# A two-image binary convolution with group norm: statistics taken with one pair less of lead

## The edit

Statistics are taken two pairs ahead in place of three on VectorE and for ScalarE's mean; the orders written out for pairs 0 to 3 go, and the loop runs from pair 0. The packing is split at row 33 in place of 28. The matmul `sum_group(n + 1)` stands behind the second chunk of pair n, and `sum_group(n + 2)` at the end of pair n is gone. At the start the first image is loaded ahead of the weights. ScalarE scales the last pair in place of GpSimd.

```diff
--- before.py
+++ after.py
@@ -45,7 +45,7 @@
 
     GRL = [(0, 2), (2, 4), (4, 6), (6, 7)]
 
-    PKR = [(0, 28), (28, 56)]
+    PKR = [(0, 33), (33, 56)]
     PKN = len(PKR)
 
 
@@ -176,6 +176,7 @@
         affine_ready = sem("affine_ready")
         signed = [sem(f"signed{h}") for h in range(2)]
         scaled = [sem(f"scaled{h}") for h in range(2)]
+        last_scaled = [sem(f"last_scaled{h}") for h in range(2)]
         packed = sem("packed")
         sums_done = sem("sums_done")
         bot_ready = sem("bot_ready")
@@ -224,8 +225,10 @@
                 sp.wait_ge(bot_done, G * n + g + 1)
                 sp.dma_start(out_v[2 * n + 1, :, lo:hi], xt[n % NB][:, 1, lo:hi]).then_inc(stored[n % NB][1], 16)
 
+            load(0, 0)
             weights()
-            for n in range(NB):
+            load(0, 1)
+            for n in range(1, NB):
                 load(n, 0)
                 load(n, 1)
 
@@ -297,6 +300,9 @@
 
             def scale(n, h, q):
                 pool.wait_ge(signed[h], signs(n, h, len(rows(n)) - 1))
+                if h == 0 and q == 1:
+
+                    pool.wait_ge(packed, packs(n, len(rows(n)) - 1))
                 if h == 1 and q == JP - 1 and there(n + 1):
 
                     pool.wait_ge(packed, packs(n + 1, 0))
@@ -327,29 +333,14 @@
             normalization()
             parameters(0)
             spread_out(1)
-            scale(0, 1, 0)
-            scale(0, 0, 0)
-            scale(0, 0, 1)
-            spread_out(2)
-            scale(0, 1, 1)
-            parameters(1)
-            scale(1, 0, 0)
-            scale(1, 0, 1)
-            scale(1, 1, 0)
-            spread_out(3)
-            scale(1, 1, 1)
-            parameters(2)
-            for n in range(2, P):
-                if n == P - 2:
-                    parameters(n + 1)
+            for n in range(P - 1):
                 scale(n, 0, 0)
                 scale(n, 0, 1)
                 scale(n, 1, 0)
                 scale(n, 1, 1)
                 if there(n + 2):
                     spread_out(n + 2)
-                if n < P - 2:
-                    parameters(n + 1)
+                parameters(n + 1)
 
         @block.scalar
         def _(act):
@@ -359,7 +350,12 @@
             def weights():
                 act.wait_ge(w_loaded, 16)
                 act.activation(wsign.rearrange("o c t -> o (c t)"), wraw, ACT.Sign).then_inc(w_signed, 1)
+
+            def weights_sum():
+                act.wait_ge(w_signed, 1)
                 act.activation(wraw, wraw, ACT.Abs, accum_out=wsum[:, :]).then_inc(w_signed, 1)
+
+            def weights_out():
                 act.wait_ge(w_turned, 1)
                 for t in range(0, TAPS, TURNS):
                     m = min(TURNS, TAPS - t)
@@ -386,7 +382,8 @@
             def sign(n, h, p):
                 act.wait_ge(group_ready, 2 * n + h + 1)
                 if n >= 1:
-                    act.wait_ge(packed, packs(n - 1, len(rows(n - 1)) - 1))
+
+                    act.wait_ge(packed, packs(n - 1, p if n >= 2 else len(rows(n - 1)) - 1))
                 lo, hi = (0, H) if n == 0 and h == 0 else rows(n)[p]
                 act.activation(s[:, h, lo:hi, :].rearrange("c h w -> c (h w)"), xt[n % NB][:, h, lo * W:hi * W], ACT.Sign,
                                saturate=False, scale=-1.0, bias=group[n % 2][:, h, 0:1]).then_inc(signed[h], 1)
@@ -394,6 +391,14 @@
             def signs_of(n, p):
                 sign(n, 0, p)
                 sign(n, 1, p)
+
+            def scale_last(h):
+                n = P - 1
+                act.wait_ge(affine_ready, 2 * P)
+                for q in range(JP):
+                    part = xt[n % NB][:, h, q * JN:(q + 1) * JN]
+                    act.activation(part, part, ACT.Identity, saturate=False, scale=xscale[n % 2][:, h:h + 1],
+                                   bias=xbias[n % 2][:, h:h + 1]).then_inc(last_scaled[h], 1)
 
             def second(n, g):
                 lo, hi = groups(n)[g]
@@ -408,56 +413,34 @@
             act.wait_ge(const_ready, 1)
             weights()
             sign(0, 0, 0)
-            mean(1)
+            weights_out()
             sign(0, 1, 0)
             sign(0, 1, 1)
+            mean(1)
+            sign(0, 1, 2)
             squares(1)
-            sign(0, 1, 2)
-            mean(2)
-            squares(2)
+            weights_sum()
             signs_of(1, 0)
-            second(0, 0)
-            second(0, 1)
-            sign(1, 0, 1)
-            mean(3)
-            sign(1, 1, 1)
-            squares(3)
-            signs_of(2, 0)
-            second(1, 0)
-            signs_of(2, 1)
-            second(1, 1)
-            mean(4)
-            signs_of(3, 0)
-            second(2, 0)
-            squares(4)
-            signs_of(3, 1)
-            second(2, 1)
-            mean(5)
-            signs_of(4, 0)
-            for n in range(3, P):
+            for n in range(P):
                 second(n, 0)
                 if there(n + 2):
+                    mean(n + 2)
                     squares(n + 2)
+                if n == P - 1:
+                    act.wait_ge(signed[1], signs(n, 1, PKN - 1))
+                    scale_last(1)
+                for g in range(1, len(groups(n))):
+                    second(n, g)
                 if there(n + 1):
                     signs_of(n + 1, 1)
-                for g in range(1, len(groups(n))):
-                    second(n, g)
-                if there(n + 3):
-                    mean(n + 3)
+                if n == P - 2:
+                    act.wait_ge(signed[0], signs(n + 1, 0, PKN - 1))
+                    scale_last(0)
                 if there(n + 2):
                     signs_of(n + 2, 0)
 
         @block.tensor
         def _(pe):
-            pe.wait_ge(ident_ready, 1)
-            pe.wait_ge(w_signed, 1)
-            for t in range(TAPS):
-                turned = conv[:, t // TURNS, :].bitcast(BF16)[:, (t % TURNS) * O:(t % TURNS + 1) * O]
-                last = pe.transpose(turned, wsign[:, :, t], ident[:, :])
-            last.then_inc(w_turned, 1)
-            pe.wait_ge(same_ready, 1)
-            pe.wait_ge(const_ready, 2)
-
             def sum_first(h):
                 pe.wait_ge(first_spread, h + 1)
                 if h == 1:
@@ -465,6 +448,16 @@
                 pe.matmul(small[:, h * CG * 3:(h + 1) * CG * 3], same[:, :, :].rearrange("c g k -> c (g k)"),
                           spread[:, h, :, :].rearrange("c k j -> c (k j)"), start=True, stop=True)\
                     .then_inc(first_summed, 1)
+
+            pe.wait_ge(same_ready, 1)
+            sum_first(0)
+            pe.wait_ge(ident_ready, 1)
+            pe.wait_ge(w_signed, 1)
+            for t in range(TAPS):
+                turned = conv[:, t // TURNS, :].bitcast(BF16)[:, (t % TURNS) * O:(t % TURNS + 1) * O]
+                last = pe.transpose(turned, wsign[:, :, t], ident[:, :])
+            last.then_inc(w_turned, 1)
+            pe.wait_ge(const_ready, 2)
 
             def sum_group(n):
                 pe.wait_ge(spread_ready, n)
@@ -495,22 +488,20 @@
                                      start=False, stop=True, skip_group_check=True)
                 last.then_inc(top_ready, 1)
 
-            sum_first(0)
             sum_first(1)
             pe.wait_ge(w_ready, (TAPS + TURNS - 1) // TURNS)
             for n in range(P + 1):
                 if there(n):
                     sums(n, 0)
-                    if n != 2:
-                        sums(n, 1)
+                    sums(n, 1)
+                    if n >= 1 and there(n + 1):
+                        sum_group(n + 1)
                 if n == P:
                     for g in range(2, len(GRL)):
                         take_out(n - 1, g)
-                elif n >= 2:
+                elif n >= 1:
                     take_out(n - 1, 1)
                 if there(n):
-                    if n == 2:
-                        sums(n, 1)
                     sums(n, 2)
                     if n == P - 1:
                         take_out(n, 0)
@@ -518,19 +509,9 @@
                     if n == 0:
                         sum_group(1)
                     sums(n, 4)
-                    if n >= 2:
-                        take_out(n, 1 if n == P - 1 else 0)
+                    take_out(n, 1 if n == P - 1 else 0)
                     sums(n, 5)
-                    if n == 1:
-                        take_out(n, 0)
-                        sum_group(3)
                     sums(n, 6)
-                    if n == 0:
-                        take_out(0, 0)
-                        take_out(0, 1)
-                        sum_group(2)
-                if n >= 2 and there(n + 2):
-                    sum_group(n + 2)
 
         @block.vector
         def _(dve):
@@ -610,7 +591,10 @@
 
             def finish_first(n, g):
                 lo, hi = groups(n)[g]
-                dve.wait_ge(scaled[0], JP * (n + 1))
+                if n == P - 1:
```

(39 more changed lines are left out.)

## The program it belongs to

```python
# x: (64, 128, 56, 56) float32, weight: (128, 128, 3, 3), 32 groups of 4 channels
def _gn(v, G=32, eps=1e-5):
    g = v.reshape(B_, G, C_ // G, H_, W_)
    m = jnp.mean(g, axis=(2, 3, 4), keepdims=True)
    s = jnp.var(g, axis=(2, 3, 4), keepdims=True)
    return ((g - m) / jnp.sqrt(s + eps)).reshape(v.shape)

def _L0_conv_ref(x, weight, gamma, beta, bn_mean, bn_var):
    residual = x
    out = sign(x)                                              # forward value
    scale = mean(abs(weight), axis=(1, 2, 3))
    out = conv3x3(out, scale * sign(weight), padding=1)        # forward value
    inv = gamma * rsqrt(var + 1e-5)
    out = out * inv + (beta - mean * inv)
    return out + residual

x = x + _L0_conv_ref(_gn(x), ...)
```

## Baseline

| what | before |
|---|---|
| median of 2 runs | 512.1 us |
| the profiled execution, its own time | 512.04 us |
| span of its profile | 510.3 us |
| PE (TensorE matmul) busy | 481.4 us, 94% |
| DVE (VectorE) busy | 481.8 us, 94% |
| ACT (ScalarE) busy | 464.4 us, 91% |
| POOL (GpSimd) busy | 398.0 us, 78% |
| DMA | 206.55 MB, mean 405 GB/s |
| granted TensorE clock | 0.997 of full speed |

### One profiled run, no edit

The page is one execution under the profiler, slowest core; times in us unless marked ns, Lnnn a source line. Parts: engine busy times, 40 slices in busy tenths (PEclk is TensorE's granted clock), DMA queues, the critical chain, the costliest instruction groups (busy, mean ns, idle before and its releaser), DMA issues.

```text
span 510.3 us, 6846 instructions
## 1 busy us (share of the span) xinstructions
PE 481.4 (94%) x2315; PEld 406.6 (80%) x2315; DVE 481.8 (94%) x547; ACT 464.4 (91%) x325; POOL 398.0 (78%) x339
## 2 busy tenths in 40 slices
PE   0398999999999999999999999999999999999995
PEld 0387888888888888888888888888888888888873
DVE  4679999999999999999999999999999999999795
ACT  3899899999999999999999999999999999999731
POOL 1247778888988888898888889888888988888990
PEclk9999999999999999999999999999999999999998
DMA  8999998999999999999999999999999999998459
GB/s 282 432 425 424 403 350 346 398 430 429 426 431 429 426 430 422 428 426 430 428 429 426 430 427 429 429 429 427 429 428 429 429 427 428 430 428 367 193 224 360
DMA packets 20625, 206.55 MB, mean 405 GB/s; under 512 B 2800, under 2 KB 3056, under 8 KB 4976
## 3 DMA queue, kind: packets, MB, share of 16 engines
q1 hardware_dynamic: 20016, 206.12, 96.3%
q10 hardware_dynamic: 576, 0.00, 0.1%
HBM read 103.35 MB, written 102.76 MB: 404 GB/s over the span
## 4 chain that ended last, share of the span: by engine, by line
PE 86%; DVE 3%; issue 1%; ACT 0%; DVEq 0%
PE conv L485 77%; PE conv L494 8%; DVE xt L616 1%; DVE xt L624 1%; PE small L472 1%; DVE pk L608 1%; ACT bot L405 0%; DVEq L95 0%; DVEq L622 0%; DVEq L614 0%
## 5 line engine op out<-in xcount | busy, mean ns | idle before, releaser
L485 PE MATMUL conv<-pk,wT 128*128 128x448 f32 x2016 | 454.1, 380 | 5.6 <-DVE pk L608 3.3
L485 PEld LDWEIGHTS conv<-pk,wT 128*128 128x128 f32 x2016 | 378.8, 189 | 53.1 <-issue 6.4
L304 POOL TENSOR_SCALAR xt<-xt,xscale,xbias 128x1568 f32<-128x1568 f32 x128 | 217.9, 1716 | 68.9 <-DVE pk L608 63.1
L391 ACT ACTIVATE s<-xt,group 128x1568 fp8e4<-128x1568 f32 (+2 forms) x128 | 197.9, 1595 | 4.1 <-DVE group L578 3.3
L616 DVE SCALAR_TENSOR_TENSOR xt<-conv,oscale,xt 128x1792 f32<-128x1792 f32 (+1 forms) x66 | 118.3, 1794 | 5.4 <-POOL xt L304 3.5
L624 DVE SCALAR_TENSOR_TENSOR xt<-bot,oscale,xt 128x1792 f32<-128x1792 f16 (+1 forms) x66 | 119.7, 1814 | 2.7 <-POOL xt L304 2.1
L405 ACT ACTIVATE bot<-conv 128x1792 f16<-128x1792 f32 (+1 forms) x66 | 94.4, 1430 | 28.8 <-PE conv L485 28.8
L608 DVE SCALAR_TENSOR_TENSOR pk<-s 128x1568 fp32r<-128x1568 fp8e4 (+2 forms) x65 | 113.1, 1740 | 4.2 <-ACT s L391 2.8
L584 DVE BATCH_NORM_STATS2 tuples<-xt 128x6 f32<-128x448 f32 x217 | 117.0, 610 | 0.0
L383 ACT ACTIVATE junk<-xt,chan 128x3136 fp8e4<-128x3136 f32 x31 | 90.0, 2902 | 0.0
L378 ACT ACTIVATE junk<-xt 128x3136 fp8e4<-128x3136 f32 x31 | 87.1, 2811 | 0.9 <-DMA xt<-in_x_dram 0.9
(11 more groups left out here) (45 smaller groups left out, 53.5 us busy)
## 6 DMA issues: line engine op xcount, KB each, us to landing
xt<-in_x_dram SPq DMA_DIRECT2D x62, 1568.0 KB, 15.1
out_dram<-xt SPq DMA_DIRECT2D x60, 1568.0 KB, 16.5
xt<-in_x_dram SPq DMA_DIRECT2D x4, 784.0 KB, 9.1
out_dram<-xt SPq DMA_DIRECT2D x6, 448.0 KB, 4.2
out_dram<-xt SPq DMA_DIRECT2D x2, 896.0 KB, 3.8
out_dram<-xt SPq DMA_DIRECT2D x2, 672.0 KB, 3.7
xt<-in_L_conv_weight_dram SPq DMA_DIRECT2D x1, 576.0 KB, 4.7
out_dram<-xt SPq DMA_DIRECT2D x2, 224.0 KB, 3.4
```

Of the source, the lines that this page charges most:

```text
L304: pool.tensor_scalar(part, part, xscale[n % 2][:, h:h + 1], xbias[n % 2][:, h:h + 1], ALU.mult, ALU.add)\
L391: act.activation(s[:, h, lo:hi, :].rearrange("c h w -> c (h w)"), xt[n % NB][:, h, lo * W:hi * W], ACT.Sign, saturate=False, scale=-1.0, b ...
L485: last = pe.matmul(conv[:, c, 0:CHUNK], wT[:, t, :], pk[n % 2][:, c * ROWS + ky:(c + 1) * ROWS + ky, kx:kx + W], start=(t == 0), stop=(t = ...
```

## A guess before measuring

The prediction took the loop to be bound by TensorE and VectorE at once, 14.88 us a pair, with the late group sum closing a longer circle: 512.1 + 17.5 - 4 = 525.6 us, predicted as 525.5, range 517 to 534.

## On the chip

Run time went up by 3.7%.

The changed kernel takes 531.56 us (median of 2 runs, 531.29 to 531.82) against 512.1 us: a ratio of 1.037, 95% interval 1.036 to 1.039.

The account below looks back on a forecast made before the run.

Parts of the forecast that it names:

- The direction and the loop: Whole kernel slower: 0.6 us for each of about 29 pairs, 17.5 us more; slower by over 2% had chance 0.72.
- a circle of one period: In the loop: two chunks, late group sum, VectorE's group mean and work to the next first finish, 15.5 us against 14.88.
- I count 4 us: Start and end of the kernel: earlier first load, shorter ScalarE queue, ScalarE's share of the last scaling win back 4 us.
- I expect no longer circle there: ScalarE's new order in the loop, both statistics then second sums, reaches its signs at about the same moment; no added time.
- The strongest way against: In the loop, fewer GpSimd collisions shorten VectorE's instructions, the circle shrinks to 14.9 us: 507 us; within 2% had chance 0.24.

## Afterwards

### Why the prediction was right on the loop and wrong on the ends

**The direction and the loop: right.** The prediction said that the group sum, moved behind the second chunk of the following pair, closes a circle of one period with VectorE's work: 15.5 us a pair in place of 14.88, 17.5 us in all. Measured are 15.48 us in the middle of the kernel, 15.52 on average from pair 2 to pair 30, and 17.5 us over that stretch. The terms hold too: from TensorE's first chunk to the end of the group sum 4.15 us (4.32 forecast), from the group mean to the next pair's sums 11.20 us (11.17 forecast), with 0.13 us between them. With this move alone, made in the kernel before, the time went from 512.83 to 529.76 us (1.033, interval 1.031 to 1.034), with 0.74 us of standing ahead of each group mean where there had been none.

**The step that failed: "I count 4 us" won back at the ends.** They cost instead. The first sums do begin 2.8 us earlier (19.39 against 22.21 us), but those of pair 2 begin 2.2 us later than before (57.78 against 55.59), and the end gives back 0.4 us. Together that is +1.8 us for a forecast of -4: 5.8 of the 6.1 us between the forecast 525.5 and the measured 531.56. The prediction looked at what is removed from the start and not at how pair 1 runs once it goes through the loop's order. There TensorE takes pair 0's second-image sums out of the accumulator already behind the fifth chunk, and for this it stood 3.5 us until ScalarE had rounded them (35.02). The granted clock fell to 0.50 of full speed, 1.2 GHz, at about 34 us, after TensorE had stood still since 31.5, and came back at about 40 us. The 36 matmuls begun at 36.19 took 9.93 us, against 7.9 us for 36 at full clock in the kernel before. So the group sum of pair 2 came at 45.95, and VectorE stood 1.0 us for it. ScalarE's second group of second sums also came at 42.37 us and not at 37.47, but ScalarE had stood 1.6 us for TensorE ahead of it, so mean and squares standing ahead of it were not what held the start. With that take-out alone put back behind the seventh chunk the time stayed at 531.71 us; but TensorE then stood 2.35 us elsewhere, the low clock came at 39 to 42.5 us, and two packings ran into scalings of GpSimd and took 1.1 and 0.9 us longer than alone. How much of the start's loss the wait, the clock and the order each make was not isolated.

**The step that was too lightly taken: "I expect no longer circle there" of ScalarE.** In words it held, since ScalarE's circle is not longer. But it is nearly as long: second sums, mean, squares, second sums and signs in 11.2 us, 30.8 to 30.9 us over two pairs, 15.4 us a pair. With the group sum one chunk earlier and GpSimd's scalings kept off the packing the kernel still took 532.04 us; with the sum earlier and half of ScalarE's squares (the statistics of a pair's first image) left out it took 521.12.

**The main cause, outright.** The change closes two circles of waits that are nearly equally long (15.48 and 15.4 us a pair), each of which holds the loop near 15.5 us a pair instead of the 14.88 at which TensorE and VectorE were both full. One runs over the late group sum (alone, in the kernel before: 529.76 us), one over ScalarE, where mean and squares now both stand between a pair's first second sums and the signs that the next packing needs (with the late sum's circle opened and GpSimd's scalings held off the packing: 532.04 us). Opening the late sum's circle alone thus gave nothing. Opening both (sum earlier, half of the squares left out) gave 10.4 us, 521.12 against 531.56. Half of the squares left out alone gave 554.76 us, with VectorE still standing 0.92 us for the late sum; the added time comes from GpSimd's first scaling, which then begins ahead of VectorE's packing and makes it 0.88 us longer (see below). That opening ScalarE's circle alone gives nothing is read from this wait and not from the time. The remaining 8.3 us to the kernel before (521.12 against 512.83) were not taken apart by a run; in that trace TensorE stands only 3.3 us in all ahead of its sums, and the early group sum costs it about 0.24 us a pair, in part by a wait for GpSimd.

**The strongest way against.** The prediction named shorter VectorE instructions, since GpSimd's would collide less, as the way to a time that is not slower. In the changed kernel VectorE's work is a little shorter in all (479.2 us busy against 481.8), but its part of the late sum's circle is not: 11.20 us from the group mean to the next pair's sums, 11.17 forecast from the kernel before. Collisions do carry weight, in the other direction: see below.

### What to carry to other kernels

Where two engines are full, price a moved instruction by the circle it closes: follow from it through every engine back to itself, and divide by the number of periods that the way spans; then look for every other circle, over two periods too, because opening the longest one gains only up to the next. A releaser in a profile is the event that came last, so read the code for what the instruction really waits for when two end within 0.1 us. And taking work away from an engine can lengthen the kernel by what it lets start earlier, so check whom that start will meet.

### What the runs showed of the hardware

A packing of VectorE (two inputs in SBUF, 128x1288) takes 1.44 to 1.50 us alone and 2.3 to 2.6 us when a GpSimd scaling of 1.66 us began 0.4 to 0.7 us ahead of it; with the scaling held back by a wait it is 1.50 again. VectorE does not share its pace with the scaling: with half of the squares left out, where GpSimd began at 306.38 and ended at 308.04, the packing (307.05) ended at 309.39, about its own length after the other's end. The Trainium skill, page "SBUF — State Buffer", section "SBUF: two separate sides", says that a VectorE instruction with two SBUF inputs and a GpSimd instruction that reads SBUF take their shared ports as an exclusive lock, and that the one that begins first keeps it for the whole instruction. The runs agree, with 0.9 to 1.1 us a meeting.

The same holds the other way round. Small GpSimd instructions on 128x2 elements, 0.19 us alone, were recorded with 1.50 to 1.61 us in the changed kernel beside VectorE's two-input instructions, for instance `xscale` at 310.53 (1.50 us) beside the packing of 310.52 (1.46 us). It matters where another engine waits for such a small instruction: with the group sum one chunk earlier TensorE stood for the spread, 0.91 us in place of 0.23 beside VectorE's finish of the second image, and TensorE's way from a pair's first sums to the end of its fourth chunk was 0.24 us longer, about half of it for this wait.

The kernel with half of the squares shows how far that goes: with 41 us less of ScalarE's busy squares (90.3 to 49.7 us) it took 23 us more, since in 29 of 31 pairs GpSimd got to its first scaling 0.6 to 1.0 us ahead of VectorE's packing and not behind it. And the one kernel with a time that spreads (the group sum one chunk earlier and nothing else, 534.43 to 545.64 us) is the one in whose trace such a meeting comes in every second pair; that the number of meetings is what differs between its runs is likely, but only one of them was traced.
